# A mixed image and text block: the projections, copies and norms beside the scan in another order

## The chip, the cores and the metric

The kernel is written by hand for one core of a Trainium2 chip. A core has five engines that run side by side and signal each other through semaphores: TensorE (PE: matrix products into PSUM), VectorE (DVE), ScalarE (ACT: functions such as Exp and Silu from tables), GpSimd (POOL) and SyncE (SP), whose queue starts most DMA transfers. The metric is the time of one execution on the device, in microseconds (us).

## The reference

```python
h = tok(x)                                   # 16x16 patches -> 192 numbers, layer norm: (16, 64, 192)
h = concatenate([h, txt], axis=1)            # (16, 141, 192)
h = h + mamba_f(norm(h)) + flip(mamba_b(flip(norm(h))))
h = h + ffn(norm(h))                         # 8 experts, the best 2 of each token

def mamba(x):                                # 384 channels, 16 states
    u, z = split(x @ in_w.T)
    u = silu(causal_conv(u, 4 taps) + conv_b)
    dt, B, C = split(u @ xproj_w.T)          # 12, 16, 16
    delta = softplus(dt @ dt_w.T + dt_b)
    h_t = exp(delta_t * A) * h_(t-1) + delta_t * B_t * u_t     # for each channel and state
    y_t = sum over states of h_t * C_t  + u_t * D
    return (y * silu(z)) @ out_w.T

def ffn(x):
    score = relu(x @ Wr1.T + br1) @ Wr2.T + br2
    w = softmax over the best 2 scores of each token
    return sum over the 2 experts e of w_e * (relu(x @ W1_e.T + b1_e) @ W2_e.T + b2_e)
```

All data are float32. There are 16 x 141 = 2256 tokens, held as 24 tiles of 94 rows.

## The kernel before

**Stages.** The patch embedding and the first norm come first (up to about 93 us), then the scan iterations, then the router, the sorting of tokens by expert, and 43 tiles of 128 rows through the experts (from about 1033 us).

**Iterations.** The 16 sequences are taken as four groups of four, each group forward (d=0) and backward (d=1). That makes eight iterations `it` = 0 to 7. In each, `KI` = 12 units k are scanned: for each of the four sequences b = k // 3 three blocks m = k % 3 of 128 channels. The first group stands written out, the next two are a loop, the last stands written out again, as `group(g, ...)` of each engine.

**One unit.** `decay` (line 499, ScalarE) writes exp(delta * A) for 16 states in 16 instructions. `mult_b` (line 1080, VectorE) writes delta * u * B to PSUM. `scan` (line 1093, VectorE) is one instruction over 16 x 141 elements. `mult_c` multiplies by C, of the 16 states the first `CM` = 14 on GpSimd (line 1380) and two on VectorE (line 1099). `sum_states` (TensorE: lines 739 and 744) adds u * D and the 16 states in PSUM. After three units `finish` (line 1117, VectorE) multiplies the sum by silu(z).

**What stands between the units.** While iteration `it` is scanned, the other engines prepare iteration `it` + 1: `proj_u` and `proj_z` (line 656) and their copies by ScalarE (`copy_u` line 419, `copy_z` line 456); the causal convolution as products with diagonal matrices (`conv` line 691; the third block on VectorE, line 1061), whose matrices `conv_taps` (line 436) writes; `copy_conv` (442); `silu_u` (449) and `silu_z` (461); the projection to dt, B and C (`xproj` 702, `copy_dbl` 468); `dt_proj` (716, `copy_dt` 475); and softplus as `softplus_exp`, `softplus_ln` (488), `softplus_add` and `softplus_mult`. The output of iteration `it` - 1 is projected in two parts, `out_proj` (728), and added to the tokens `h` by `add_out` (1126). Most of these pass through the one PSUM buffer `pg`, so each product waits until the copy of the one ahead of it is done. The SP queue writes the rows of B and C to DRAM and loads them back, spread to all partitions, two sequences ahead.

**What sets the order.** Every engine works off its instructions in the order in which they are written. Which step stands at which k is a hand-written table in the form of `if k == ...` in each engine's `group`, with `next_inputs` and `next_inputs_late` on TensorE for what stands ahead of and behind the sum of unit k - 2. A step that waits holds up all that stand behind it on its engine. The decays have two buffers, so decay k may start when scan k - 2 has ended; the scan's output has three, so scan k needs the sum of unit k - 3.

**The last iteration** has nothing to prepare. Beside it the first 18 tiles of h are normed for the experts (`statistics`, `root`, `reciprocal_root`, `normalise_xa`), transposed (`turn_xa` line 757, `copy_xa` 554) and sent through the router (`router` 771, `relu_router` 562, `scores` 781), three tiles at a time as n = 0 to 5. The last six tiles (n = 6 and 7) follow after its end. `copy_scores` (1193) and `ranks` (1201 to 1205) prepare the choice of experts.

## Time and profile before

| | |
|---|---|
| median of 3 runs | 1282.67 us (1282.21 to 1283.02) |
| profiled execution, its own time | 1281.77 us |
| its span, first to last instruction | 1280.0 us |
| TensorE matmul, busy | 1026.3 us (80%) |
| VectorE | 1018.1 us (80%) |
| ScalarE | 765.2 us (60%) |
| GpSimd | 581.5 us (45%) |
| mean granted clock of TensorE | 0.893 of full speed |
| scan iterations, first scan to end of last sum | 93 to 979 us |

The page cuts the span into 40 slices of 32 us and gives for each the busy share in tenths, the granted clock of TensorE and what the DMA engines moved:

```profile
DVE  1775999799989989989998998999876655655552
PEclk8865988998998998998899999878799569999997
DMA  7140233222223222322222322232333712222223
```

Slices 3 to 31 hold the scan iterations. A busy share names no bound by itself: the question is on which engine the work follows without gaps, and what ends the gaps that are there. An execution's own time is about 1.8 us longer than its span.

### The profile page before, as it was taken

Reading aid. Unit: us, or ns where it says so; the run is one execution under the profiler, and the core shown is the slowest. Engines: PE = TensorE matmul, PEld = TensorE weight load, DVE = VectorE, ACT = ScalarE, POOL = GpSimd, SP = SyncE. Lnnn points to the kernel's source line nnn. Section 1 sums busy time; section 2 is a strip of 40 time slices with the busy share of each in tenths; the row PEclk is TensorE's granted clock in tenths of the full one; section 3 lists DMA queues with packets and bytes.
Section 4 is the critical chain, followed back from the end, with each engine's and each line's share of the span. In section 5 each row is a group of like instructions: output and inputs, shape, how many; then the busy total and the mean of one; then the engine's idle time right before and its main releaser. Section 6 shows DMA issues by size and latency. Waiting matters only on the chain.

```text
span 1280.0 us, 18601 instructions
## 1 busy us (share of the span) xinstructions
PE 1026.3 (80%) x6422; PEld 921.0 (72%) x6422; DVE 1018.1 (80%) x929; ACT 765.2 (60%) x2077; POOL 581.5 (45%) x275
## 2 busy tenths in 40 slices
PE   4867887896987888798798788876687469999994
PEld 3744776776777687787677678776577259999984
DVE  1775999799989989989998998999876655655552
ACT  0366897779588687877958868775461113333331
POOL 0002454454445545545454554543542156666663
PEclk8865988998998998998899999878799569999997
DMA  7140233222223222322222322232333712222223
GB/s 203 43 150 1 73 104 116 73 75 73 89 79 125 73 73 79 119 97 75 73 83 75 136 73 73 75 110 107 99 109 101 210 20 39 38 38 40 38 38 76
DMA packets 40500, 107.95 MB, mean 84 GB/s; under 512 B 9411, under 2 KB 27802, under 8 KB 32202
## 3 DMA queue, kind: packets, MB, share of 16 engines
q1 hardware_dynamic: 30766, 97.33, 23.0%
q0 software_dynamic: 8256, 8.64, 4.7%
q10 hardware_dynamic: 1403, 1.01, 0.3%
q8 instruction: 44, 0.72, 0.2%
q14 instruction: 31, 0.25, 0.1%
HBM read 97.74 MB, written 10.17 MB: 84 GB/s over the span
## 4 chain that ended last, share of the span: by engine, by line
issue 31%; POOL 21%; DVE 20%; PE 18%; ACT 5%; ACTq 2%; DMA 1%; POOLq 1%; DVEq 0%
POOL work L1380 14%; DVE work L1093 9%; PE px L744 6%; DVE px L1080 5%; PE pg L656 3%; POOL xp_w L1348 3%; POOL acts L1351 2%; PE pg L691 2%; ACTq L403 2%; ACT work L499 2%; PE pg L771 1%; DMA sums<-acts,xp_w 1%; POOL xp_w L1356 1%; POOL sums L1364 1%; PE pg L781 1%
## 5 line engine op out<-in xcount | busy, mean ns | idle before, releaser
L1380 POOL TENSOR_TENSOR work<-work 128x1974 f32<-128x1974 f32 x96 | 419.7, 4372 | 554.9 <-DVE work L1099 554.9
L1093 DVE TENSOR_TENSOR_SCAN work<-work,px 128x2256 f32<-128x2256 f32 x96 | 465.3, 4847 | 33.3 <-ACT work L499 31.5
L744 PE MATMUL px<-work,ident 128*128 128x141 f32 x3072 | 439.2, 306 | 61.2 <-POOL work L1380 61.2
L499 ACT ACTIVATE work<-acts,negA 128x140 f32<-128x140 f32 x1536 | 472.9, 399 | 16.8 <-DVE work L1093 16.3
L744 PEld LDWEIGHTS px<-work,ident 128*128 128x128 f32 x3072 | 428.8, 211 | 66.7 <-issue 66.6
L1080 DVE TENSOR_TENSOR px<-acts,work 128x2256 f32<-128x2256 f32 x96 | 241.2, 2513 | 3.1
L656 PE MATMUL pg<-xT,work 96*128 (+1 forms) x368 | 106.3, 435 | 27.7 <-ACT acts L456 13.2
L656 PEld LDWEIGHTS pg<-xT,work 96*128 96x128 f32 x368 | 71.7, 204 | 53.0 <-issue 37.0
L1364 POOL DMA_INDIRECT sums<-acts,xp_w x43 | 83.7, 1947 | 46.0 <-POOL xp_w L1356 35.8
L610 ACT ACTIVATE acts<-pg,acts 128x128 f32<-128x128 f32 x132 | 38.9, 365 | 105.8 <-PE pg L944 105.8
L935 PE MATMUL px<-acts 128*128 128x192 f32 x516 | 92.4, 329 | 0.0
L935 PEld LDWEIGHTS px<-acts 128*128 128x128 f32 x516 | 82.1, 190 | 2.1 <-ACT acts L610 0.3
L610 ACT ACTIVATE acts<-px,acts 128x128 f32<-128x128 f32 x126 | 37.1, 365 | 73.9 <-PE px L944 73.9
L1303 DVE COPY acts<-work 96x1536 f32 x43 | 41.5, 964 | 40.3 <-DVE acts L1320 37.7
L739 PE MATMUL px<-acts,diagD 128*128 128x141 f32 x192 | 45.7, 322 | 32.3 <-DVE acts L1117 32.3
L691 PE MATMUL pg<-upad,diag_conv 128*128 128x282 f32 x240 | 62.7, 414 | 6.6 <-ACT acts L442 5.7
L739 PEld LDWEIGHTS px<-acts,diagD 128*128 128x128 f32 x192 | 34.3, 204 | 46.2 <-DVE acts L1117 37.3
L944 PE MATMUL pg<-acts 96*128 96x128 f32 x528 | 64.7, 280 | 0.5 <-DVE acts L1311 0.5
L944 PEld LDWEIGHTS pg<-acts 96*128 96x128 f32 x528 | 63.8, 197 | 0.9 <-DVE acts L1311 0.9
L728 PE MATMUL pg<-out_w,acts 128*94 128x192 f32 x252 | 46.2, 340 | 21.3 <-DVE h L1126 16.9
L1351 POOL DMA_INDIRECT acts<-normalised,xp_w x43 | 46.3, 1077 | 35.1 <-POOL xp_w L1348 32.7
L691 PEld LDWEIGHTS pg<-upad,diag_conv 128*128 128x128 f32 x240 | 45.7, 195 | 21.8 <-ACT acts L442 8.9
(160 smaller groups left out, 1017.7 us busy)
## 6 DMA issues: line engine op xcount, KB each, us to landing
work<-bc_rows SPq DMA_DIRECT2D x64, 1128.0 KB, 8.4
work<-in_W2b SPq DMA_DIRECT2D x8, 579.0 KB, 10.1
work<-in_W1T SPq DMA_DIRECT2D x8, 576.0 KB, 9.6
work<-in_patches SPq DMA_DIRECT2D x1, 2304.0 KB, 16.8
out<-sums SPq DMA_DIRECT2D x1, 1692.0 KB, 7.0
sums<-h SPq DMA_DIRECT2D x1, 1440.0 KB
normalised<-acts SPq DMA_DIRECT2D x2, 480.0 KB
work<-in_patches SPq DMA_DIRECT2D x1, 768.0 KB, 8.2
```

The lines of the kernel that those rows point to most:

```text
L499: last = nc.scalar.activation(rows[:, n, t0:t1], delta[:, s, m, b * L + t0:b * L + t1], ACT.Exp, scale=negA[:, d, m, n:n + 1])
L610: last = nc.scalar.activation(mid[:, s % 2, f, :], pair[s % 2][:, bank, ST * (f - fs[0]):ST * (f - fs[0] + 1)], ACT.Relu, bias=w2[s % 2][: ...
L656: last = nc.tensor.matmul(dst[:, half, 0:HG], in_w[0:KD, d, c, 128 * m:128 * (m + 1)], xT[0:KD, c, bass.ds(g * GT + half * HG, HG)], start ...
L691: last = nc.tensor.matmul(dst[:, half, 0:HG], diag_conv[:, m, k, :], upad[:, m, 2 * half:2 * half + 2, o:o + L], start=(k == 0), stop=(k = ...
L739: nc.tensor.matmul(dst, diagD[:, d, m, :], us[:, d, m, b * L:(b + 1) * L], start=(m == 0), stop=False, skip_group_check=True)
L744: last = nc.tensor.matmul(dst, ident[:, :], X[:, k % 3, n * L:(n + 1) * L], start=False, stop=(n == NS - 1), skip_group_check=True)
L935: last = nc.tensor.matmul(px[:, 2 + s % 2, 0:D], mid[:, s % 2, f, :], w2[s % 2][:, D * f:D * (f + 1)], start=(f == 0), stop=(f == FM - 1))
L944: last = nc.tensor.matmul(pair[s % 2][:, 2 * f // FM, ST * (f % (FM // 2)):ST * (f % (FM // 2) + 1)], w1[s % 2][0:KD, c, 128 * f:128 * (f ...
L1080: nc.vector.tensor_tensor(by_state(inc), du[:, s, m, b * L:(b + 1) * L].unsqueeze(1).to_broadcast([128, NS, L]), by_state(bc[:, b % 2, 0, ...
L1093: nc.vector.tensor_tensor_scan(x, dec, add, 0.0, ALU.mult, ALU.add).then_inc(scan_d, 1)
L1364: pool.indirect_dma_start(acc, bass.IndirectOffsetOnAxis(to_now[:, s:s + 1], 0), ye[:, s], None, compute_op=ALU.add).then_inc(ye_st[s], 16)
L1380: nc.gpsimd.tensor_tensor(x, x, bc[:, b % 2, 1, 0:CM * L], ALU.mult).then_inc(hc_pool, 1)
```

## The change

Only the order of work and a few divisions of it are changed; the computation is the same.

- **Beside iterations 0 to 6:** the three z projections and copies go from k = 2 to 4 to k = 8 to 11, after the dt projections. The convolution's products and copies are one a step. `out_proj` of the iteration before moves from k=4 (ahead of the sum) to k=3 (behind it) with its first part, which waits for the second `copy_conv`; its second part stays behind the sum at k=4. `silu_u` goes from k=6 to k=5, `silu_z` from k=6 to k=11, and `copy_dbl`, `copy_dt` and the softplus steps are one unit earlier.
- **Iteration 0** has its own table: the last two z projections of iteration 0, its `silu_z` and the steps for iteration 1 are spread over k = 0 to 4.
- **Iteration 7:** `statistics` goes from k=2 to k=0, `add_out` from k = 4, 5 to 3, 4, and `turn_xa`, `router` and `scores` are one n a step.
- **The sum over states** has the states that VectorE multiplied (two) ahead of those of GpSimd (14). In the last unit of all GpSimd multiplies 6 states and VectorE 10.
- **The end:** `out_proj` of iteration 7 is split by what it needs: its first four tiles go ahead of the last unit's sum, and are added and normed first (three of them are n = 6); the last two tiles follow. The scores of n < 4 and of n >= 4 stand in two banks of `pg`.

```diff
+CM_LAST = 6
@@ ScalarE, group
-                        if begins(it) and k == 0:
-                            copy_z(0, 0, 1)
-                            copy_z(0, 0, 2)
-                            silu_z(0, 0)
-                            if k == 2:
-                                copy_conv(it + 1, e, e, 0)
-                                copy_conv(it + 1, e, e, 1)
-                            if k == 3:
-                                copy_z(it + 1, e, 0)
-                                copy_z(it + 1, e, 1)
-                            if k == 4:
-                                copy_z(it + 1, e, 2)
-                            if k == 6:
-                                silu_u(it + 1, e)
-                                silu_z(it + 1, e)
...
+            def first_steps(k, e):
+                if k == 0:
+                    copy_z(0, 0, 1)
+                if k == 1:
+                    copy_z(0, 0, 2)
+                    copy_u(1, 0)
+                    copy_u(1, 1)
+                if k == 2:
+                    copy_u(1, 2)
+                    first_tap(1, e, e)
+                    conv_taps(1, e)
...
+            def early_steps(it, k, e):
...
+                if k == 2:
+                    copy_conv(it + 1, e, e, 0)
+                if k == 3:
+                    copy_conv(it + 1, e, e, 1)
+            def late_steps(it, k, e):
+                if k == 5:
+                    silu_u(it + 1, e)
+                if k == 6:
+                    copy_dbl(it + 1)
...
+                if k == 11:
+                    copy_z(it + 1, e, 2)
+                    silu_z(it + 1, e)
@@ TensorE
+            def early_inputs(it, n, e, k, late):
...
+                if k == 3 and late:
+                    pe.wait_ge(c_cp, CP * (it + 2))
                     out_proj(it - 1, e, 0)
+                if k == 4 and late:
                     pe.wait_ge(h_add, 2 * it - 1)
                     out_proj(it - 1, e, 1)
+            def late_inputs(n, k, late):
+                if k == 5 and late:
                     xproj(*n)
...
+                if k >= 8 and k < 11 and late:
+                    proj_z(*n, k - 8)
+            def last_inputs(it, e, k, late):
...
+                if k >= 6 and not late:
+                    scores(k - 6)
+                    if k < 10:
+                        turn_xa(k - 4)
+                if 5 <= k < 11 and late:
+                    router(k - 5)
...
-            for k in (KI - 2, KI - 1):
-                sum_states(2 * NG - 1, 1, k)
-            out_proj(2 * NG - 1, 1, 0, pair[1])
-            out_proj(2 * NG - 1, 1, 1, px[:, 0:2, :])
...
+            sum_states(2 * NG - 1, 1, KI - 2)
+            pe.wait_ge(r_act, 6)
+            out_proj(2 * NG - 1, 1, 0)
+            sum_states(2 * NG - 1, 1, KI - 1, True)
+            out_proj(2 * NG - 1, 1, 1, pair[1])
+            turn_xa(6)
+            router(6)
+            scores(6)
+            turn_xa(7)
+            router(7)
+            scores(7)
```

**TensorE around the output projection.** Iteration 1 before, from the third z projection (line 656) to the first product of the sum of unit 3. Line 728 is `out_proj`, lines 739 and 744 are a sum.

```order
L656 MATMUL pg<-xT,work 128x282 [waits z_cp]
L656 MATMUL pg<-xT,work 128x282 x3
L728 MATMUL pg<-out_w,acts 94x192 [waits y_part,z_cp]
L728 MATMUL pg<-out_w,acts 94x192 x11
L739 MATMUL px<-acts,diagD 128x141
L744 MATMUL px<-work,ident 128x141 [waits hc_pool,hc_vec]
L744 MATMUL px<-work,ident 128x141 x15
L728 MATMUL pg<-out_w,acts 94x192 [waits h_add]
L728 MATMUL pg<-out_w,acts 94x192 x5
L739 MATMUL px<-acts,diagD 128x141 [waits y_part]
```

And now. Line 766 is `out_proj`, lines 778, 782 and 785 are a sum, and the rows begin with the end of the sum of unit 1.

```order
L785 MATMUL px<-work,ident 128x141 x13
L766 MATMUL pg<-out_w,acts 94x192 [waits y_part,c_cp]
L766 MATMUL pg<-out_w,acts 94x192 x11
L778 MATMUL px<-acts,diagD 128x141
L782 MATMUL px<-work,ident 128x141 [waits hc_vec]
L782 MATMUL px<-work,ident 128x141
L785 MATMUL px<-work,ident 128x141 [waits hc_pool]
L785 MATMUL px<-work,ident 128x141 x13
L766 MATMUL pg<-out_w,acts 94x192 [waits y_part,h_add]
```

The first part of `out_proj` stood ahead of the sum of unit 2 and waited for the copies of z (z_cp). It stands one sum earlier and waits for the copies of the convolution (c_cp). The second part still waits for the addition of the first part to h (h_add).

**ScalarE around Silu of u.** Iteration 1 before, from the decays at k=5 and 6 (line 499) to `copy_dbl` (line 468). Line 449 is `silu_u`, line 461 `silu_z`.

```order
L499 ACTIVATE work<-acts,negA 128x140 [waits scan_d]
L499 ACTIVATE work<-acts,negA 128x140 x15
L499 ACTIVATE work<-acts,negA 128x140 [waits scan_d]
L499 ACTIVATE work<-acts,negA 128x140 x15
L449 ACT_TABLE_LOAD [waits op_mm,conv_d]
L449 ACTIVATE acts<-acts 128x1692 [waits c_cp]
L461 ACTIVATE acts<-acts 128x1692 [waits z_cp]
L499 ACT_TABLE_LOAD
L499 ACTIVATE work<-acts,negA 128x140 [waits scan_d]
L499 ACTIVATE work<-acts,negA 128x140 x15
L468 ACTIVATE dbl<-pg 44x564 [waits bc_st,dt_mm,xp_mm]
```

And now, from decay 5 (line 507) on; line 457 is `silu_u`, line 476 `copy_dbl`.

```order
L507 ACTIVATE work<-acts,negA 128x140 [waits scan_d]
L507 ACTIVATE work<-acts,negA 128x140 x15
L457 ACT_TABLE_LOAD [waits op_mm,conv_d]
L457 ACTIVATE acts<-acts 128x1692 [waits c_cp]
L507 ACT_TABLE_LOAD
L507 ACTIVATE work<-acts,negA 128x140 [waits scan_d]
L507 ACTIVATE work<-acts,negA 128x140 x15
L476 ACTIVATE dbl<-pg 44x564 [waits bc_st,dt_mm,xp_mm]
```

`silu_u` with its table load stood behind decay 6 and stands ahead of it; it still waits for both parts of `out_proj` (op_mm). `silu_z` is no longer beside it.

**ScalarE in iteration 0.** Before, from decay 0 to decay 1: lines 456 `copy_z`, 461 `silu_z`, 419 `copy_u`, 436 the taps.

```order
L499 ACTIVATE work<-acts,negA 128x140 [waits aneg]
L499 ACTIVATE work<-acts,negA 128x140 x15
L456 ACTIVATE acts<-pg 128x564 [waits z_mm] x2
L461 ACT_TABLE_LOAD
L461 ACTIVATE acts<-acts 128x1692 [waits z_cp]
L419 ACTIVATE upad<-pg 128x4x141 [waits conv_mm,u_mm]
L436 ACTIVATE diag_conv<-ident,conv_w 128x128 [waits conv_mm]
L436 ACTIVATE diag_conv<-ident,conv_w 128x128 x7
L499 ACT_TABLE_LOAD
L499 ACTIVATE work<-acts,negA 128x140 x16
```

And now, from decay 0 to decay 2: lines 464 `copy_z`, 427 `copy_u`.

```order
L507 ACTIVATE work<-acts,negA 128x140 [waits aneg]
L507 ACTIVATE work<-acts,negA 128x140 x15
L464 ACTIVATE acts<-pg 128x564 [waits z_mm]
L507 ACTIVATE work<-acts,negA 128x140 x16
L464 ACTIVATE acts<-pg 128x564 [waits z_mm]
L427 ACTIVATE upad<-pg 128x4x141 [waits conv_mm,u_mm] x2
L507 ACTIVATE work<-acts,negA 128x140 [waits scan_d]
L507 ACTIVATE work<-acts,negA 128x140 x15
```

Between decay 0 and decay 1 there stood two copies of z, `silu_z`, a copy of u and the taps; now one copy of z stands there. Ahead of decay 2 stand another copy of z and two of u.

## Rows read from the trace of the kernel before

**Rows 1.** Waits of VectorE, 130 to 980 us: waiter, releaser: us, times, longest.
```profile
DVE acts L1117 <- PE px L744: 43.6, 11, 8.8
DVE work L1093 <- ACT work L499: 15.0, 11, 4.0
```

**Rows 2.** VectorE's timeline, iteration 3: start, length, line, count, [idle before, releaser].
```profile
425.68 4.85 DVE L1093 TENSOR_TENSOR_SCAN work<-work,px 128x2256 f32<-128x2256 f32 x1
...
460.63 4.85 DVE L1093 TENSOR_TENSOR_SCAN work<-work,px 128x2256 f32<-128x2256 f32 x1 [1.20 <-ACT work L499]
470.10 0.60 DVE L1117 TENSOR_TENSOR acts<-px,acts 128x423 f32<-128x423 f32 x1 [4.62 <-PE px L744]
470.62 0.94 DVE L1126 TENSOR_TENSOR h<-h,pg 94x768 f32 x1
...
482.25 4.84 DVE L1093 TENSOR_TENSOR_SCAN work<-work,px 128x2256 f32<-128x2256 f32 x1
...
532.78 4.85 DVE L1093 TENSOR_TENSOR_SCAN work<-work,px 128x2256 f32<-128x2256 f32 x1
```

**Rows 3.** TensorE's timeline of the same iteration.
```profile
461.82 4.14 PE L728 MATMUL pg<-out_w,acts 128*94 128x192 f32 x24 [0.73 <-ACT acts L456]
...
466.04 4.02 PE L744 MATMUL px<-work,ident 128*128 128x141 f32 x32
471.61 2.19 PE L728 MATMUL pg<-out_w,acts 128*94 128x192 f32 x12 [1.55 <-DVE h L1126]
...
495.94 6.55 PE L744 MATMUL px<-work,ident 128*128 128x141 f32 x32
```

**Rows 4.** ScalarE's timeline of the same iteration, around two table loads.
```profile
473.91 1.28 ACT L449 ACT_TABLE_LOAD   x1 [2.48 <-PE pg L728]
475.20 1.61 ACT L449 ACTIVATE acts<-acts 128x1692 f32<-128x1692 f32 x1
...
512.55 1.28 ACT L488 ACT_TABLE_LOAD   x1
```

**Rows 5.** VectorE's timeline, scans 0, 1 and 2 of iteration 0.
```profile
92.99 4.85 DVE L1093 TENSOR_TENSOR_SCAN work<-work,px 128x2256 f32<-128x2256 f32 x1 [1.89 <-ACT work L499]
...
112.05 4.85 DVE L1093 TENSOR_TENSOR_SCAN work<-work,px 128x2256 f32<-128x2256 f32 x1 [11.30 <-ACT work L499]
...
123.17 4.85 DVE L1093 TENSOR_TENSOR_SCAN work<-work,px 128x2256 f32<-128x2256 f32 x1 [3.36 <-ACT work L499]
```

**Rows 6.** ScalarE's timeline, iteration 0: a copy of z, and decay 1.
```profile
97.70 0.64 ACT L456 ACTIVATE acts<-pg 128x564 f32<-128x564 f32 x1 [4.28 <-PE pg L656]
...
107.02 4.94 ACT L499 ACTIVATE work<-acts,negA 128x140 f32<-128x140 f32 x16
```

**Rows 7.** TensorE's timeline, iteration 0: a projection.
```profile
93.57 4.10 PE L656 MATMUL pg<-xT,work 96*128 96x282 f32 x8 [6.19 <-ACT acts L456]
```

**Rows 8.** VectorE's timeline, iteration 7 and the end.
```profile
917.15 4.85 DVE L1093 TENSOR_TENSOR_SCAN work<-work,px 128x2256 f32<-128x2256 f32 x1 [4.05 <-ACT work L499]
...
950.92 4.85 DVE L1093 TENSOR_TENSOR_SCAN work<-work,px 128x2256 f32<-128x2256 f32 x1 [2.28 <-ACT work L499]
962.01 0.60 DVE L1117 TENSOR_TENSOR acts<-px,acts 128x423 f32<-128x423 f32 x1 [6.24 <-PE px L744]
...
965.31 4.84 DVE L1093 TENSOR_TENSOR_SCAN work<-work,px 128x2256 f32<-128x2256 f32 x1
...
1002.56 0.20 DVE L1193 TENSOR_TENSOR upad<-pg,acts 94x48 f32<-94x48 f32 x1 [10.37 <-PE pg L781]
```

**Rows 9.** TensorE's timeline: scores and router in iteration 7, a router at the end.
```profile
949.03 1.09 PE L781 MATMUL pg<-acts 96*94 96x8 f32 x12
949.97 2.12 PE L771 MATMUL pg<-xT,acts 96*96 96x282 f32 x8
...
993.35 4.07 PE L771 MATMUL pg<-xT,acts 96*96 96x282 f32 x8
```

**Rows 10.** Windows view, 50 us: busy us of PE, PEld, DVE, ACT, POOL; clock, DMA, GB/s.
```profile
450.00:500.00 50.00, 43.64 (x272) 38.22 (x271) 44.01 (x23) 40.55 (x112) 23.76 (x6) 0.94 0.28 95
```

More of the change, by code:

```diff
@@ L258, in router_in, with score_cols, by_pool @@
             return pair[1] if n == 7 else pg
-        SC = 288
+        def score_cols(n):
+            return pg[0:TP, n // 4, 2 * D + 3 * NE * (n % 4):2 * D + 3 * NE * (n % 4 + 1)]
+        def by_pool(it, k, last):
+            return CM_LAST if last and k == KI - 1 else CM
         def of_batch(x, b):
@@ L552, in copy_xa @@
+                        if not more:
+                            last_steps(k)
+                            continue
+                        if begins(it):
+                            first_steps(k, e)
+                        else:
+                            early_steps(it, k, e)
+                        late_steps(it, k, e)
             def copy_xa(n):
@@ L595, in _ @@
             group(NG - 1, True)
-            root(6, TP, 3 * GTILES, GTILES)
-            for n in (6, 7):
-                copy_xa(n)
-            for n in (6, 7):
-                relu_router(n)
+            root(6, TP, 3 * GTILES, 4)
+            copy_xa(6)
+            relu_router(6)
+            root(7, TP, NT - 2, 2)
+            copy_xa(7)
+            relu_router(7)
             act.wait_ge(top_in, 1)
@@ L788, in next_inputs @@
+            def early_inputs(it, n, e, k, late):
+                if k == 0 and not late:
                     proj_u(*n, 0)
[L789 removed]
+                if k == 0 and late:
+                    proj_u(*n, 1)
+                if k == 1 and not late:
                     proj_u(*n, 2)
[L791 to L797 removed]
@@ L1154, in group @@
                             normalise_xa(0, 3 * GTILES)
-                        if more and k == 10:
+                        if more and k == 9:
                             softplus_add(it + 1, e)
@@ L1163, in group @@
                             conv(it + 1, e, e)
-                        if more and k == 10:
+                        if more and k == 9:
                             softplus_mult(it + 1, e)
-                        mult_c(it, k)
+                        mult_c(it, k, not more)
             conv(0, 0, 0)
```

260 lines of the change are left out of this document (128 added, 132 removed).

## The prediction

> **What bounds the kernel now.** I read four views, in this order. The page says that VectorE and TensorE are each busy for about 80% of the span, which names no bound. So I took the waits of VectorE over the eight scan iterations: nearly all its idle time stands in two rows [rows 1]. The one is the gate product of line 1117 waiting for TensorE's sum over states (43.6 us), the other the scan of line 1093 waiting for the decays of ScalarE (15.0 us after 130 us, and more before). Then VectorE's timeline over one iteration: between two iterations' first scans lie 107.10 us, of which VectorE idles 1.20 and 4.62 us [rows 2]. The rest, 101.3 us, is its own work without a gap. **VectorE bounds the scan iterations, and what a new order of the other engines can give is VectorE's idle time and no more.** I call the iterations 0 to 7, the units of work in each k = 0 to 11, and S(k) the start of scan k; a plain unit is 7.7 us long (scan 4.85, product with B 2.5, its part of the product with C 0.45).
>
> Third, I followed the 4.62 us back. The product of line 1117 at k=4 needs the sum over states of unit 2. TensorE comes to that sum only after the first output projection (461.82, 4.14 us), which waits for ScalarE's last copy of z, which stands behind decay 4 [rows 3]. The sum then starts at 466.04 and VectorE goes on at 470.10, 4.6 us late [rows 2, 3]. Fourth, the ends: in iteration 0 scan 1 waits 11.30 and scan 2 waits 3.36 us [rows 5], and in iteration 7 there are waits of 4.05, 2.28 and 6.24 us, and 37.25 us pass from the last scan at 965.31 to the last scores at 1002.56 [rows 8].
>
> **The change part by part.** The sum is made against the profiled execution's own time, 1281.77 us (0.9 below the median of 1282.67, or 0.07%).
>
> *Iterations 1 to 6.* VectorE's present idle time in them: 43.6 less the two of the last iteration (6.24 and 8.82) is 28.5, six of these being waits of 4.6; 15.0 less 4.05 and 2.28 and about 1.1 of iteration 0 is 7.6. Together 36 us, or 6.0 each. The z projections and copies go from k=2..4 to k=8..11, and the first output projection moves one step earlier, to stand behind the second convolution copy. I laid each engine's new order out over the durations of the rows. TensorE then has, between S(1) and S(4): sum, convolution, sum, convolution, sum, output projection, sum; it ends the sum of unit 2 about 1 us ahead of the product at k=4. So the 4.6 us goes, and the wait of 1.20 us at k=4 also, since only one copy now stands between two decays.
>
> What is late next is k=6. The second output projection still waits for the addition to h at k=4 (470.62, 0.94 us), starts at 471.61 and takes 2.19 [rows 2, 3]. Now Silu of u waits for it in step 5, ahead of decay 6 and not behind it. Counted from the same addition: table load at 473.91 (1.28), Silu 1.6, table load 1.28, decay 4.94 [rows 4, 6] ends at 483.0. Scan 6 now starts at 482.25 [rows 2]. That is a wait of 0.8 us if TensorE runs at its full 2.4 GHz. But TensorE stands idle for 2.5 to 5 us ahead of this projection, and after such gaps the trace has the same 32 matmuls of a sum at 6.55 instead of 4.02 us [rows 3]; then the projection takes up to 4.1, and the wait is 2.7. Two other places have only half a microsecond in hand: the sum of unit 5, which now has a dt projection ahead of it that waits for ScalarE's copy at k=7, and the sum of unit 11 behind the third u projection at k=1. A sum at the low clock costs about 1 to 2 us there. I take a remainder of 2.1 us an iteration (0.8 to 2.7 at k=6, of which 1.4; 0.7 for the other two): **gain 36 - 6 x 2.1 = 23.5 us**, with 31 (0.8 left) and 12 (4 left) as ends.
>
> Two ScalarE table loads (2.6 us) are added to each iteration, since Silu of z no longer runs beside Silu of u. They stand in step 11, behind k=9 where VectorE has 3.7 us of extra work; by my layout decay 0 of the next iteration still ends 3 us ahead of its scan. Cost nothing; without that cover 2.6 x 6 = 16 us. The softplus steps one unit earlier are hidden by the same slack, and GpSimd's queue and SP's loads keep their order.
>
> The trace shows a table load of 1.28 us that starts with no idle time behind the decays [rows 4]. *The Trainium skill (ScalarE: Activation LUTs, What ACT_TABLE_LOAD costs) puts beside the load a drain of some 1.38 us, 2.66 us a switch. By that, the two switches between the output projection and decay 6 would cost 2.8 us more, and the sum would be 16 us higher. No row here shows the drain, so I do not count it.*
>
> *Iteration 0.* Decay 1 now stands behind one copy and not behind two copies of z, Silu of z with two table loads, a copy of u and eight tap writes. Decay 0 ended at 92.9, so with a copy (0.6) and 4.94 decay 1 is done at 98.5 instead of 112.0, and scan 1 starts at 100.7: 11.3 earlier [rows 5, 6]. Then the chain of z, u and u projections comes ahead of decay 2: each is 4.10 us at the low clock [rows 7] and a copy 0.64 [rows 6]. From 93.6: projection to 97.7, copy to 99.05, projection to 103.2, copy to 103.9, projection to 108.1, copy 108.8, decay 2 to 113.75. Scan 2 starts there, 9.4 us ahead of 123.17. Scan 3 at 124.0 has its decay in time, and scan 4 waits under 1 us, where 1.1 was waited twice before. **Gain 10.5 us**, ends 9 and 13 (projections at full clock would be 2.1 each).
>
> *Iteration 7.* The statistics move from k=2 to k=0, the additions to h one step earlier, and transposes, router and scores are one a step. The wait of 4.05 goes: the xT copies no longer stand in pairs ahead of decay 6. But from k=6 on TensorE has in each step scores 1.1, a transpose of six short matmuls (under 0.7), a sum of 4.4 and a router of 2.1 [rows 3, 9], and it waits some 1 us for the relu between router and scores: 9.2 us against VectorE's 7.7. The product at k=7 comes out 3.0 us late, the one at k=10 2.4 late; the sum of unit 2 behind the late output projection at the low clock costs 2.1, and two decays 1.3. That is 8.8 us of waits in place of 12.6 (4.05, 2.28, 6.24) [rows 8]. **Gain 4 us**, ends 0 and 9.
>
> *The end.* Moving 8 of 14 states of the last unit to VectorE costs it 1.2 us and takes 2.5 from GpSimd; both are covered, since TensorE is 5 us behind then. The first part of the output (four of six tiles) is now projected, added and normed ahead of the last sum, and the last part has two tiles. By my layout the last scores come 33 us after the last scan at full clock and 41 at the low one, against 37.25 [rows 8], because the two routers now run one after the other with a square root between them, and a router takes 4.07 us at the low clock and 2.12 at full [rows 9]. **Gain 1 us**, ends +4 and -3.5.
>
> From the last scores on nothing is changed. The expert weights are asked for some 4 us later after the last scan than before, and by the page's slices the DMA has fallen silent well before the first of them is read; I cost that at nothing, and every microsecond beyond that cover would add one.
>
> Sum: 23.5 + 10.5 + 4 + 1 = 39 us, 1281.8 - 39 = **1242.5 us**.
>
> **The rivals.** *Clean:* TensorE's work is spread more evenly, so it stays at full clock at the tight places. Then 0.8 us is left an iteration (gain 31), iteration 0 gives 12, the last 8, the end 4: 55 us, 1227. For it: 43.64 us busy and a granted clock of 0.94 in a stretch of 50 us [rows 10]. Against it: the gap ahead of the second output projection stays.
>
> *Low clock at the tight places:* 4 us stay in each iteration (gain 12), iteration 0 gives 9, the last 1, the end -3.5: 19 us, 1263. For it the sum of 6.55 us in the middle of an iteration, and the gaps in step 11, where TensorE has no work but a sum. *The Trainium skill (TensorE: Matmul & The Clock Gate, Part 1: The HAM clock gate) says that TensorE falls back to 1.2 GHz when it has stood idle and returns after sustained work; the 6.55 against 4.02 us agrees.* The table drain, if it were there, would end at 1259 and has 2 in 100 of this case.
>
> *TensorE becomes the bound (slower):* it is busy 43.64 us in 50 at a clock of 0.94 [rows 10], some 90 us an iteration, and between two low-clock stretches everything is in series with ScalarE's copies. At the low clock a sum is 1.6 times as long [rows 3] and a projection 1.9 times [rows 9], so with half of an iteration at the low clock TensorE needs some 90 x 1.35 = 121 us, 14 more than the 107 now: 6 x 14 = 84 less the 15 of both ends, 1351. It decides from a fifth to a quarter of the work at the low clock (90 x 1.18 = 107). Against it: the new order leaves TensorE no more idle than the old.
>
> **Chances.** Forecast 0.50 (1234 to 1252 by itself), clean 0.22, low clock at the tight places 0.20, TensorE bound 0.03, and 0.05 for a gain smaller than 19 us, with no change in 0.03 of it. The range of 1225 to 1261 leaves out the lower half of the clean case, the upper half of the low-clock case and the rest, 2 in 10. Faster by over 0.2% 0.94, within 0.2% (2.6 us, about what a measurement of this kernel can tell from no change) 0.03, slower 0.03.
>
> **What would show it.** VectorE's waits over iterations 1 to 6 should fall from 36 to about 13 us, the product at k=4 should wait for nothing, and scan 6 should wait 1 to 3 us for ScalarE behind Silu of u. Scan 1 of iteration 0 should start near 100.7 and scan 2 near 113.8, behind three projections. In iteration 7 the products at k=7 and k=10 should wait for TensorE. From the last scan to the last scores it should be 33 to 41 us. A wait at k=4 that stays, a wait of over 5 us anywhere in iterations 1 to 6, or a granted clock below 0.8 there would make the prediction wrong.

## The result: 1271.12 us, and the profile after

| | before | after |
|---|---|---|
| median | 1282.44 us (1282.11 to 1283.02, 4 runs) | 1271.12 us (1269.42 to 1271.97, 4 runs) |
| profiled execution | 1281.77 us | 1269.42 us |
| its span | 1280.0 us | 1267.5 us |
| mean granted clock | 0.893 | 0.885 |

The ratio is 0.9927, with an interval of 0.9907 to 0.9947. The change gains 11.3 us. The forecast was 39 us with a range from 21 to 57, so the sign was right, and the time lies 10 us outside the range. In a second set of six runs the changed kernel came to 1271.00 us, with a ratio of 0.9936 [0.9910, 0.9963].

Where the time went, from the starts of the scans in the two profiled executions:

| stretch | before | after | difference | forecast |
|---|---|---|---|---|
| start to scan 0 of iteration 0 | 93.0 | 90.6 | -2.4 | 0 |
| iteration 0 | 116.7 | 105.1 | -11.6 | -10.5 |
| iterations 1 to 6 | 644.0 | 639.9 | -4.1 | -23.5 |
| iteration 7, to its last scan | 111.6 | 114.3 | +2.7 | -4 |
| last scan to last scores | 37.3 | 36.7 | -0.6 | -1 |
| to the end | 277.4 | 280.9 | +3.5 | 0 |

The first row moves without a cause in the change: over the changed kernel and its variants below, scan 0 starts between 89.3 and 93.5 us. The last row does not. It is 277.4 us in both traces of the old order (the kernel before, and the control with the same filler below) and 279.6 to 283.6 in all nine of the new. In the stretch of the experts TensorE waits for gathered rows of tokens 8.2 and 8.3 us in the old order and 10.2 to 12.4 in the new. Why the same code waits longer there stays open. Three rows missed, the one of iterations 1 to 6 by 19 us, iteration 7 by 7 and the end by 3.5.

The waits of VectorE over iterations 1 to 6 before (195 to 835 us), waiter, releaser, us, times, longest, are of the view of [rows 1]:

```profile
DVE acts L1117 <- PE px L744: 28.3, 8, 4.6
DVE work L1093 <- ACT work L499: 7.6, 8, 1.2
```

And after, in the same view and stretch:

```profile
DVE acts L1165 <- PE px L785: 18.8, 12, 4.8
DVE work L1140 <- ACT work L507: 14.4, 6, 2.5
```

Six waits of 4.6 us are gone. In their place stand twelve for a late sum, 1.6 us each, and six for a decay, 2.4 each. VectorE's timeline of iteration 3 (scan 0 at 409.02) answers to [rows 2]:

```profile
423.04 0.60 DVE L1165 TENSOR_TENSOR acts<-px,acts 128x423 f32<-128x423 f32 x1 [1.50 <-PE px L785]
...
448.90 0.57 DVE L1165 TENSOR_TENSOR acts<-px,acts 128x423 f32<-128x423 f32 x1
...
463.56 4.85 DVE L1140 TENSOR_TENSOR_SCAN work<-work,px 128x2256 f32<-128x2256 f32 x1 [2.45 <-ACT work L507]
...
476.75 0.60 DVE L1165 TENSOR_TENSOR acts<-px,acts 128x423 f32<-128x423 f32 x1 [0.68 <-PE px L785]
```

The product at k=4 (448.90) waits for nothing, as forecast. The waits now stand at k=1, 6 and 7, the three places that the prediction named. TensorE's timeline of the same iteration shows why they are as long as they are; it answers to [rows 3]:

```profile
415.08 2.92 PE L698 MATMUL pg<-xT,work 96*128 x8 [2.51 <-ACT upad L427]
...
418.27 1.15 PE L782 MATMUL px<-work,ident 128*128 128x141 f32 x4
419.21 3.79 PE L785 MATMUL px<-work,ident 128*128 128x141 f32 x28
...
442.80 0.65 PE L782 MATMUL px<-work,ident 128*128 128x141 f32 x4
...
450.39 3.87 PE L766 MATMUL pg<-out_w,acts 128*94 128x192 f32 x12 [3.56 <-DVE h L1174]
...
469.54 1.21 PE L755 MATMUL pg<-dbl,dt_w 12*128 12x282 f32 x4 [2.60 <-ACT acts L483]
...
472.08 4.63 PE L785 MATMUL px<-work,ident 128*128 128x141 f32 x28
```

In front of each of the three places TensorE stood idle for 2.5 to 3.6 us, and what follows is long: the third projection of u and the sum behind it, the second output projection, and the sum behind the dt projection (that projection itself, at 1.21 us, is not). The second output projection takes 3.87 us where it took 2.19 [rows 3]. The same piece of line 782 takes 1.15 us at k=1 and 0.65 at k=3. The windows view of the same trace, over that projection, shows a granted clock (first number behind the counts) of 0.54:

```profile
450.40:454.10 3.70, 3.70 (x13) 3.33 (x14) 3.70 (x3) 0.00 (x0) 0.91 (x1) 0.54 0.00 0
```

Before, over the same projection, it was 1.00:

```profile
471.60:473.80 2.20, 2.19 (x14) 2.18 (x15) 2.20 (x1) 0.00 (x0) 0.00 (x0) 1.00 0.02 7
```

So TensorE worked there at its lower level of 1.2 GHz and not at 2.4. ScalarE's timeline shows the rest of the path to scan 6, and answers to [rows 4]:

```profile
454.36 1.28 ACT L457 ACT_TABLE_LOAD   x1 [8.06 <-PE pg L766]
...
457.29 1.28 ACT L507 ACT_TABLE_LOAD   x1
458.58 4.94 ACT L507 ACTIVATE work<-acts,negA 128x140 f32<-128x140 f32 x16
```

From 450.39 on nothing has slack: projection, load, Silu, load and decay end at 463.5, 2.45 us late.

Iteration 0 went as laid out. VectorE's timeline answers to [rows 5], with scans 0, 1 and 2:

```profile
90.60 4.85 DVE L1140 TENSOR_TENSOR_SCAN work<-work,px 128x2256 f32<-128x2256 f32 x1 [1.90 <-ACT work L507]
...
98.28 4.85 DVE L1140 TENSOR_TENSOR_SCAN work<-work,px 128x2256 f32<-128x2256 f32 x1
...
111.10 4.85 DVE L1140 TENSOR_TENSOR_SCAN work<-work,px 128x2256 f32<-128x2256 f32 x1 [5.06 <-ACT work L507]
```

Scan 1 waits for nothing, and scan 2 comes 20.5 us behind scan 0 (forecast 20.8). It stands behind the projections of [rows 7], which take 4.10 us each as they did there.

In iteration 7 the product at k=7 waits 5.23 us, and scan and product at k=10 wait 3.55 and 5.04, all for TensorE. TensorE's timeline there, one step of it, answers to [rows 9]:

```profile
906.88 1.25 PE L824 MATMUL pg<-acts 96*94 96x8 f32 x12 [0.96 <-ACT acts L603]
907.99 1.16 PE L800 MATMUL pg<-ident,acts 94*96 94x94 f32 x6
908.93 0.73 PE L778 MATMUL px<-acts,diagD 128*128 128x141 f32 x2
909.46 1.15 PE L782 MATMUL px<-work,ident 128*128 128x141 f32 x4
910.40 3.95 PE L785 MATMUL px<-work,ident 128*128 128x141 f32 x28
914.18 2.06 PE L815 MATMUL pg<-xT,acts 96*96 96x282 f32 x8
917.21 1.34 PE L824 MATMUL pg<-acts 96*94 96x8 f32 x12 [0.96 <-ACT acts L603]
```

From scores to scores it is 10.3 us, against VectorE's 7.7 and the forecast's 9.2.

### The profile page after: what moved, and what is told of

The parts are those of the page before. It is cut to its first block and busy times, and to the rows that moved or that the text cites. A ratio compares the mean times of both kernels' runs of the same rounds, so it can differ in the third digit from the quotient of the medians.

```text
span 1267.5 us, 18512 instructions
## 1 busy us (share of the span) xinstructions
PE 1036.4 (82%) x6422; PEld 933.5 (74%) x6422; DVE 1020.9 (81%) x938; ACT 779.6 (62%) x2092; POOL 583.4 (46%) x275
## 3 DMA queue, kind: packets, MB, share of 16 engines
q10 hardware_dynamic: 1403, 1.01, 0.3%
## 5 line engine op out<-in xcount | busy, mean ns | idle before, releaser
L785 PE MATMUL px<-work,ident 128*128 128x141 f32 x2672 | 371.3, 300 | 5.2 <-POOL work L1434 5.2
L785 PEld LDWEIGHTS px<-work,ident 128*128 128x128 f32 x2672 | 364.7, 206 | 6.5 <-POOL work L1434 6.0
L698 PE MATMUL pg<-xT,work 96*128 (+1 forms) x368 | 117.6, 471 | 39.6 <-ACT upad L427 16.8
L698 PEld LDWEIGHTS pg<-xT,work 96*128 96x128 f32 x368 | 76.6, 218 | 65.5 <-issue 47.3
L1418 POOL DMA_INDIRECT sums<-acts,xp_w x43 | 87.9, 2043 | 44.8 <-POOL xp_w L1410 34.9
L778 PE MATMUL px<-acts,diagD 128*128 128x141 f32 x192 | 49.8, 347 | 44.4 <-DVE acts L1165 44.4
L778 PEld LDWEIGHTS px<-acts,diagD 128*128 128x128 f32 x192 | 39.6, 226 | 63.0 <-DVE acts L1165 50.7
L766 PE MATMUL pg<-out_w,acts 128*94 128x192 f32 x276 | 59.5, 381 | 27.9 <-DVE h L1174 27.9
L782 PE MATMUL px<-work,ident 128*128 128x141 f32 x400 | 78.3, 329 | 0.0
L766 PEld LDWEIGHTS pg<-out_w,acts 128*94 128x94 f32 x276 | 52.2, 193 | 32.0 <-DVE h L1174 29.3
L782 PEld LDWEIGHTS px<-work,ident 128*128 128x128 f32 x400 | 68.7, 231 | 0.0
## 6 DMA issues: line engine op xcount, KB each, us to landing
work<-in_W2b SPq DMA_DIRECT2D x8, 579.0 KB, 10.5
work<-in_W1T SPq DMA_DIRECT2D x8, 576.0 KB, 10.2
```

What stands on the lines that cost most here:

```text
L698: last = nc.tensor.matmul(dst[:, half, 0:HG], in_w[0:KD, d, c, 128 * m:128 * (m + 1)], xT[0:KD, c, bass.ds(g * GT + half * HG, HG)], start ...
L766: last = nc.tensor.matmul(dst[0:TP, o // 2, D * (o % 2):D * (o % 2) + D], us[:, d, m, TP * j:TP * (j + 1)], out_w[:, d, m, :], start=(m == ...
L778: nc.tensor.matmul(dst, diagD[:, d, m, :], us[:, d, m, b * L:(b + 1) * L], start=(m == 0), stop=False, skip_group_check=True)
L782: nc.tensor.matmul(dst, ident[:, :], X[:, k % 3, n * L:(n + 1) * L], start=False, stop=False, skip_group_check=True)
L785: end = nc.tensor.matmul(dst, ident[:, :], X[:, k % 3, n * L:(n + 1) * L], start=False, stop=(n == cm - 1), skip_group_check=True)
L1418: pool.indirect_dma_start(acc, bass.IndirectOffsetOnAxis(to_now[:, s:s + 1], 0), ye[:, s], None, compute_op=ALU.add).then_inc(ye_st[s], 16)
```

## The experiments

The theory after the result: the waits of iterations 1 to 6 are made by TensorE's low clock at three places that have no slack, behind gaps of 2.5 to 3.6 us. The rivals: the order itself (each step has too much in series, whatever the clock), or the place of Silu of u alone. Iteration 7 is an account of its own. All kernels are the changed kernel with one edit unless said otherwise. Each ratio is to the kernel before of the same set: 1280.91 us for the first four, 1279.48 for four others, 1280.13 for the control.

**The third projection of u behind the sum.**

```diff
@@ TensorE
-                if k == 1 and not late:
+                if k == 1 and late:
                     proj_u(*n, 2)
@@ ScalarE
                 if k == 1:
                     copy_u(it + 1, 1)
+                if k == 2:
                     copy_u(it + 1, 2)
                     first_tap(it + 1, e, e)
-                if k == 2:
                     copy_conv(it + 1, e, e, 0)
```

> The changed kernel, with the third u projection of iterations 2 to 7 put behind the sum over states at k=1 and not ahead of it, and ScalarE's copy of it with the first tap moved from step 1 to step 2. In the changed kernel VectorE's product at k=1 waits 1.5 to 4.8 us for the sum of unit 11 in each of iterations 1 to 6, 13.8 us in all. Theory order (the projection stands in front of the sum and waits for ScalarE's copy): that wait goes, 11 to 14 us faster, near 1258. Theory clock (the wait is there because TensorE's clock has fallen, wherever the projection stands): the sum and the convolutions are still slow, the wait moves to k=2 to 4 and under 5 us are gained.

Measured: 1266.28 us, ratio 0.9886 [0.9852, 0.9919], some 5 us under the changed kernel. The wait at k=1 is gone in all six iterations. But the waits of VectorE over 195 to 835 us are:

```profile
DVE work L1140 <- ACT work L507: 15.0, 7, 2.8
DVE acts L1165 <- PE px L785: 14.0, 7, 2.3
```

The late sums are now at k=7, 2.1 to 2.3 us each where they were 0.6 to 1.7. TensorE's timeline shows the same dt projection as above, now at 2.24 us, and the projection ahead of Silu of u at 4.15:

```profile
447.30 4.15 PE L766 MATMUL pg<-out_w,acts 128*94 128x192 f32 x12 [3.88 <-DVE h L1174]
...
466.75 2.24 PE L755 MATMUL pg<-dbl,dt_w 12*128 12x282 f32 x4 [2.08 <-ACT acts L483]
```

So moving the projection is enough to take away the wait at k=1; the next run shows that the clock alone takes away most of it, too. The gain expected from it did not come: 13.8 us of waits were removed and only some 5 showed in the time. The dt projection is at 2.24 us in all six iterations, where in the changed kernel it is in one, and the second output projection at 4.15 in five of them, where it was 3.56 to 3.87. Here an edit of the order that leaves gaps ahead of these pieces moved the loss.

**Matmuls that nobody reads, in the gaps.** A small matmul into columns that are free, 18 times ahead of the second output projection (its output is 32 partitions by 88 columns), and 12 times each ahead of the third projection of u and the second dt projection (128 by 88). All work of the kernel stays.

```diff
+            def fill(dst, count):
+                for _ in range(count):
+                    nc.tensor.matmul(dst, ident[:, 0:dst.shape[0]], ident[:, 0:88], start=True, stop=True, ...)
...
                 if k == 1 and not late:
+                    fill(px[:, 5, 424:512], 12)
                     proj_u(*n, 2)
...
                 if k == 4 and late:
+                    fill(pg[96:128, 1, 400:488], 18)
                     pe.wait_ge(h_add, 2 * it - 1)
                     out_proj(it - 1, e, 1)
...
                 if k == 7 and not late:
+                    fill(px[:, 5, 424:512], 12)
                     dt_proj(*n, 1)
```

> The changed kernel with matmuls that nobody reads put into three gaps of TensorE in iterations 1 to 6: 18 (32 columns wide) ahead of the wait of the second output projection, 12 ahead of the third u projection at k=1 and 12 ahead of the second dt projection at k=7. They compute nothing of the output. Theory clock: the second output projection falls from 3.87 to 2.2 us, the wait at k=6 from 2.4 to 0.8 us, the one at k=1 from 1.5 to 4.8 to under 0.5, the one at k=7 from 0.7 to 0: 3 to 3.5 us an iteration, 18 to 21 us in all, near 1251. Theory order: the durations stay and the time is that of the changed kernel, 1271, or longer where fillers reach past the gap.

Measured: 1249.93 us, ratio 0.9752 [0.9716, 0.9788], 21 us under the changed kernel. TensorE's timeline of iteration 3 (line 831 is the filler):

```profile
409.13 2.14 PE L698 MATMUL pg<-xT,work 96*128 x8
...
439.13 2.92 PE L831 MATMUL pg<-ident 128*32 128x88 f32 x36
442.82 2.19 PE L766 MATMUL pg<-out_w,acts 128*94 128x192 f32 x12 [0.78 <-DVE h L1182]
```

And the windows view over the same projection, and over iterations 1 to 6 (620.4 us, where the changed kernel has 639.9 with a clock of 0.91):

```profile
442.80:444.90 2.10, 2.08 (x13) 2.07 (x14) 2.10 (x1) 0.00 (x0) 0.00 (x0) 1.00 0.00 0
```

```profile
196.30:816.70 620.40, 564.77 (x3806) 510.29 (x3805) 603.84 (x296) 510.21 (x1351) 315.47 (x72) 0.96 0.26 91
```

Nothing of the order is changed, TensorE has more to do, and the kernel is 1.7% faster. Scan 6 waits 0.77 to 0.83 us in all six iterations, which is the 0.8 that the prediction gave for the full clock. All waits of the six iterations come to 13.9 us, 2.3 each. The clock is the cause of 19 of the 33 us, and this run shows it. Two places kept more than was expected. At k=1 it is 2.85 us in iteration 4, where TensorE first stands idle for 2.17 us with the releaser "issue", and 0.98 in the first. At k=7 it is 0.74 to 0.87, where 0 was expected: the twelve matmuls take 2.9 us, and the dt projection follows them without a gap, so they may hold it up themselves.

**Silu of u one unit later again.** The steps from `silu_u` to the softplus stand at k = 6 to 10, the z projections at k = 9 to 11.

```diff
-                if k == 5:
-                    silu_u(it + 1, e)
                 if k == 6:
-                    copy_dbl(it + 1)
+                    silu_u(it + 1, e)
...
-                if k == 5 and late:
-                    xproj(*n)
                 if k == 6 and late:
+                    xproj(*n)
+                if k == 7 and late:
                     dt_proj(*n, 0)
...
-                if k >= 8 and k < 11 and late:
-                    proj_z(*n, k - 8)
+                if k in (9, 10) and late:
+                    proj_z(*n, k - 9)
+                if k == 11 and not late:
+                    proj_z(*n, 2)
```

> The changed kernel with Silu of u and all that hangs on it (the projection to dt, B and C, the dt projections, softplus) one unit later again, where they stood before the change; the z projections and copies stay late, in k=9 to 11. Theory: the 2.4 us that scan 6 waits in each iteration are Silu of u standing ahead of decay 6 behind the second output projection; they go (14 us in six iterations). The two waits at k=1 stay. If nothing else comes, 1257; but z now crowds into k=10 and 11 ahead of decay 0 of the next iteration, with under 1 us in hand, so I expect 5 to 14 us faster than the changed kernel. Rival: the wait of 2.4 us is taken over by one at k=7 or k=0 of the same size and the time is unchanged.

Measured: 1291.76 us, ratio 1.0077 [1.0044, 1.0109], slower than both kernels. The wait at k=6 is gone, but the waits over 195 to 850 us have grown elsewhere:

```profile
DVE acts L1166 <- PE px L784: 30.9, 6, 5.2
DVE work L1141 <- ACT work L507: 18.2, 6, 3.6
```

The rows of TensorE and ScalarE ahead of iteration 4 (its scan 0 is at 530.06) show the third z projection and its copy:

```profile
516.07 4.10 PE L697 MATMUL pg<-xT,work 96*128 x8 [4.64 <-ACT acts L464]
520.21 0.64 ACT L464 ACTIVATE acts<-pg 128x564 f32<-128x564 f32 x1 [4.28 <-PE pg L697]
```

Scan 0 of each iteration from 1 on waits 2.9 to 3.6 us for its decay, which stands behind this copy and Silu of z with its two table loads. The product at k=1 waits 5.0 to 5.2 for a sum that stands behind the third projection of u (4.10 us long in iteration 3, behind a gap of 5.55). I had expected a gain of 5 to 14 us and missed this: the steps at k = 8 to 11 had no room for one more. The six waits for ScalarE at k=6 are a price of the new order that buys room at the end of the iteration.

**Scores and transposes behind the sum, iteration 7.**

```diff
-                if k >= 6 and not late:
+                if k >= 6 and late:
                     scores(k - 6)
                     if k < 10:
                         turn_xa(k - 4)
```

> The changed kernel with the scores and the transpose of each step of iteration 7 behind the sum over states and not ahead of it, so that ScalarE's relu runs beside the sum. In the changed kernel a step of TensorE there takes 10.4 us, and VectorE waits 15.2 us in the iteration (5.2 at k=7, 3.6 and 5.0 at k=10). Theory order (TensorE's serial chain of router, relu, scores, transpose, sum sets the step): the step falls by 1 to 1.4 us and the sum comes 3.4 us earlier in its step: 5 to 9 us faster. Rival (TensorE's total work is the bound there): the sum is only moved within the step, and 0 to 2 us are gained.

Measured: 1261.98 us, ratio 0.9845 [0.9811, 0.9878], 9 under the changed kernel, of which the profiled execution shows 6.6 in this iteration (114.3 to 107.7 us). The waits of VectorE from 835 to 945 us:

```profile
DVE work L1140 <- ACT work L507: 7.7, 4, 2.8
DVE acts L1165 <- PE px L785: 0.9, 1, 0.9
```

In the changed kernel TensorE is the releaser there for 14.8 us. Here the relu no longer stands in series ahead of the sum, and over the whole iteration the granted clock is 0.83 where it was 0.79. What is late now is the decay, which on ScalarE stands behind the copy of the transpose. This part of the loss falls from 15.2 to 8.6 us by order alone; how much of that is the series and how much the clock was not separated.

**The changed kernel again, and the fill of one gap alone.** In the second set the changed kernel was run beside its variants. 

> The changed kernel itself, once more, on the same chip as the three below, so that they can be set against it. About 1271, and in iterations 1 to 6 again 30 to 34 us of waits at k=1, 6 and 7.

Measured: 1271.00 us, with 32.3 us of waits at the same places. One of them is another: the product at k=7 of iteration 1 waits 0.63 us, where it waited 1.69.

```diff
                 if k == 4 and late:
+                    fill(pg[96:128, 1, 400:488], 18)
                     pe.wait_ge(h_add, 2 * it - 1)
```

> The changed kernel with the 18 unread matmuls ahead of the second output projection alone; they compute nothing of the output. Theory clock, place by place: the projection falls to 2.2 us and the wait at k=6 from 2.4 to 0.8 us, 10 us in six iterations; the waits at k=1 stay as they are (13 to 14 us in all), since TensorE idles again before them. About 1261. Rival (one filler keeps the clock up for the whole iteration): the waits at k=1 fall too and the time comes near the 1250 of the kernel with all three fillers.

Measured: 1254.88 us, ratio 0.9804 [0.9761, 0.9848], 16 us under the changed kernel beside it. The waits over 195 to 835 us:

```profile
DVE acts L1171 <- PE px L785: 13.2, 9, 2.2
DVE work L1146 <- ACT work L507: 4.8, 6, 0.8
```

The wait for the decay falls from 14.8 to 4.8 us, the 10 that were expected. Some 4 us more came at k=1 and 7 (17.5 to 13.2), most of it in iteration 4, where the product at k=1 waits 1.81 us and not 4.97. So neither theory is quite right: the fill acts beyond its place, but far from the 1250 of the rival. How a filler at k=4 helps a sum of the next iteration stays open.

**The same filler in the kernel before.** A control, with the 18 matmuls ahead of the same projection:

```diff
                 if k == 4 and prev:
+                    fill(pg[96:128, 1, 400:488], 18)
                     pe.wait_ge(h_add, 2 * it - 1)
                     out_proj(it - 1, e, 1)
```

> The kernel before, with the same 18 matmuls that nobody reads ahead of its second output projection (k=4, behind the sum), a control for the run that put them into the changed kernel and gained about 16 us. Theory (the low clock costs time only where the new order has put a projection with no slack behind it): in the kernel before this projection already ran at 2.19 us behind a gap of 1.55 us, and nothing that VectorE waits for in the next 8 us hangs on it, so the time stays within 3 us of the kernel before, and the waits at k=4 (4.6 and 1.2 us) stay. Rival (more TensorE work raises the clock everywhere, whatever the order): waits for late sums shrink too and the time falls by 8 us or more.

Measured: 1281.20 us against 1280.13, ratio 1.0006 [0.9989, 1.0023]. The waits over 195 to 840 us stay:

```profile
DVE acts L1123 <- PE px L744: 28.2, 7, 4.6
```

So more matmuls as such do nothing: at this place the projection had run at the full level without them, and no wait elsewhere shrank. The fill pays where a piece with no slack would otherwise run at the low clock, and at this place it is the new order that has such a piece.

**The parts together.** Scores behind the sum, u behind the sum, and 18 and 6 fillers:

> The changed kernel with the third u projection behind the sum at k=1, with the scores and transposes of iteration 7 behind the sum, 18 unread matmuls ahead of the second output projection and 6 ahead of the second dt projection. By the single gains: k=1 13.8, k=6 10, k=7 0 to 4, iteration 7 some 7: 31 to 35 us below the changed kernel, near 1238. Iterations 1 to 6 should keep 0.8 us of wait at k=6 and at most 1 at k=7. Rival: the place of the projection leaves the k=7 wait at 2.1 as it was in the run with that edit alone, and 1247 is the end.

Measured: 1244.29 us, ratio 0.9720 [0.9676, 0.9764], 27 us under the changed kernel and not the 31 to 35 expected. Scan 6 keeps 0.8 us in four iterations but waits 2.01 in iterations 4 and 5. In iteration 4 the addition to h ends at 545.57, and the projection that needs it starts only at 546.86, right behind the last filler. A filler that ends too late costs what it was to save.

And with 9 fillers ahead of the third projection of u instead of moving it:

```diff
                 if k == 1 and not late:
+                    fill(px[:, 5, 424:512], 9)
                     proj_u(*n, 2)
...
                 if k == 4 and late:
+                    fill(pg[96:128, 1, 400:488], 18)
...
                 if k == 7 and not late:
+                    fill(px[:, 5, 424:512], 6)
...
-                if k >= 6 and not late:
+                if k >= 6 and late:
                     scores(k - 6)
```

> The changed kernel with the three fillers (18, 9 and 6 matmuls that nobody reads: the last two shorter, so that they end inside their gaps) and with the scores and transposes of iteration 7 behind the sum; the third u projection stays ahead of the sum at k=1. All-filler run 1250 less 7 of iteration 7 less some 0.8 us an iteration at k=7: 1238 to 1243. Theory order at k=1: it keeps a wait of about 3 us in iteration 4, where the loop begins anew, which the kernel above does not have.

Measured: 1243.12 us, ratio 0.9716 [0.9679, 0.9753], at the upper edge of what was expected. The product at k=1 of iteration 4 waits 1.64 us, not some 3. The two kernels cannot be told apart. Both beat both kernels above, by 27 to 28 us the changed one of the same set and by 35 to 36 the kernel before. The waits over 195 to 835 us of the second (the 2.7 is at k=7 of iteration 2, where the sum ran at the low level in spite of the six matmuls; in iterations 4 to 6 that wait is gone):

```profile
DVE acts L1173 <- PE px L785: 7.6, 6, 2.7
```

## Why the prediction was wrong

**What bounds the kernel: right.** VectorE's own work in iterations 1 to 6 is 101.1 us each after ((639.9 - 33.3) / 6) and 101.3 before. Nearly all of the gain there is idle time, as the prediction had it: VectorE is busy for 604.1 us of these iterations after and for 604.7 before.

**Iterations 1 to 6: the step that failed.** VectorE's waits there should have fallen "from 36 to about 13 us" and are 33.3. The prediction removed 36 us of idle time and put back "a remainder of 2.1 us an iteration". The first half came true: 4.6 us at k=4 and the 1.2 ahead of it are gone. The remainder is 5.5 us an iteration (33.3 / 6), and that is a gain of 4.1 (the starts of the scans) where 23.5 were forecast. Its terms:

- k=6: taken 1.4 between 0.8 and 2.7, measured 2.20 to 2.51. The chain was laid out right, and both ends of the bound hold (0.77 to 0.83 with the gap filled). I took a value between them, and in the changed kernel the piece runs near its low end every time (3.56 to 3.87 us in all six iterations).
- k=7: measured 0.63 to 0.69 in five iterations and 1.69 in one, 0.84 in the mean, from 0.7 for this and k=1 together.
- k=1: measured 1.50 to 1.93 in four iterations, 2.55 in the first and 4.75 in the fourth, 2.3 in the mean. I had said myself that a sum at the low clock costs 1 to 2 us there, and then booked less than half of one.

The term at k=1 has a second part, the gap in front of it. ScalarE's timeline before, around scan 0 of iteration 3 (425.68), shows decay 1 and a copy of u:

```profile
422.82 4.95 ACT L499 ACTIVATE work<-acts,negA 128x140 f32<-128x140 f32 x16 [1.49 <-DVE work L1093]
430.30 0.64 ACT L419 ACTIVATE upad<-pg 128x564 f32<-128x564 f32 x1 [2.53 <-PE pg L656]
```

And after, around scan 0 at 409.02:

```profile
409.48 4.93 ACT L507 ACTIVATE work<-acts,negA 128x140 f32<-128x140 f32 x16
414.32 0.62 ACT L427 ACTIVATE upad<-pg 128x564 f32<-128x564 f32 x1
```

Decay 1 began 2.9 us ahead of scan 0 and now begins 0.5 behind it, since the copies of z and Silu of z now stand in step 11. The copy was free for TensorE's result before; now TensorE's projection is done at 412.6 and its copy stands behind the decay until 414.32, so the third projection comes behind a gap of 2.51 us. "Cost nothing" for what went to step 11 was right for decay 0, which ends 3.2 us ahead of its scan (forecast 3), and wrong one decay later. The run with Silu of u at k=6, which fills the end of the iteration further, had 5.2 us at this place. In iteration 4 the first projection of u also starts late, behind 1.49 us with the releaser "issue", at a point where the loop begins its second pass. That this belongs to the loop was not tried.

The three low-clock terms have one mistake in common. I priced them between the full and the low clock, as though the slow case came in part of the iterations. In the changed kernel a wait of the low-clock size comes at k=6 in all six and at k=1 in all six. With the fillers the remainder is 2.3 us, near the 2.1 that I forecast as the mean. That they agree is chance: the prediction had only 0.8 left at the full clock, all of it at k=6, and the other 1.5 stand at k=1, most of it in iteration 4, and at k=7, where the filler may be the reason. The rival "low clock at the tight places", with 4 us left and 1263 as its time, named the mechanism and was itself 1.5 us an iteration too small.

**A row misread.** The prediction says that a sum takes 6.55 in place of 4.02 us "after such gaps", meaning 2.5 to 5 us. The sum of 6.55 us at 495.94 stands behind a much shorter gap, which [rows 3] does not show:

```profile
495.30 0.84 PE L739 MATMUL px<-acts,diagD 128*128 128x141 f32 x2 [1.10 <-DVE acts L1117]
```

The granted clock over 495.9 to 500.0 is 0.50, so it was the low level, but 1.10 us of idle time stood right ahead of it (and 0.82 ahead of the projection before). Read rightly, the row says that a short gap is enough at times, which speaks for the low-clock case and not for the middle.

**The clock page.** *The Trainium skill (TensorE: Matmul & The Clock Gate, Part 1: The HAM clock gate) has TensorE fall back to 1.2 GHz when it stands idle and return after sustained work.* The trace agrees, with 0.54 of full speed over the projection behind a gap of 3.56 us and 1.00 behind a filled one. Believing it, I still weighed it as one case of several.

**Table loads: no drain, as taken.** The two added loads stand in step 11 (390 to 402 us). ScalarE's timeline shows the first of them right behind a copy, with no idle time:

```profile
396.01 0.62 ACT L464 ACTIVATE acts<-pg 128x564 f32<-128x564 f32 x1
396.64 1.28 ACT L469 ACT_TABLE_LOAD   x1
```

The Silu behind it starts at 397.94, as the load ends.

**Iteration 0: right** in size (11.6 for 10.5) and in place.

**Iteration 7: wrong in sign.** The step of TensorE, taken at 9.2 us, is 10.3. Its terms were scores 1.1 (1.17 to 1.43), a transpose "under 0.7" (1.16), a sum of 4.4 (5.2 to 5.4; 908.93 to 914.18 in the rows above), a router 2.1 (2.06) and a wait of 1 (0.96). Two terms, transpose and sum, were taken from the full clock, and they stand behind the gap of 0.96 us for the relu. Over the sum, 908.9 to 914.3, the granted clock was 0.79. A step longer than VectorE's by 2.6 us and not 1.5 adds up from unit to unit: 13.8 us of TensorE's waits at k = 7 and 10 in place of 5.4; the product at k=4 waits 1.0 for the forecast 2.1, and the decays cost 0.5 for 1.3. The wait of 4.05 us at k=6 is gone.

**The end: right,** 36.7 us of a forecast 33 to 41. Beyond the last scores the prediction booked nothing, and 3.5 us came. Its reason was that nothing is changed there and that the DMA has time to spare for the weights; both traces of the old order against all nine of the new say that the stretch did get longer, by 2 to 6 us, with the cause open.

## What to carry to other kernels

When work is moved so that a stretch has no slack left, look for idle time of TensorE in front of each piece on that stretch, and price the piece at the low level, whole and not as an average: at the costliest place here it ran low in all six iterations. A gap that cannot be closed can be filled with matmuls that nobody reads. It was worth 21 us in the changed kernel for three places, where the piece behind is waited for, and nothing in the kernel before for one where it is not. The fill has to end before the piece could start, or it makes the piece late. In this kernel a step with a wait for another engine inside (router, relu, scores) did better behind the sum that is waited for.

## What was not expected of the hardware

- TensorE is busy for 548.0 of 639.9 us in the six iterations, and the mean granted clock reads 0.91 (0.93 before). Still the second output projection ran at the low level each time (3.56 to 3.87 us, and 2.19 in the kernel before). A mean clock near 0.9 says nothing of the pieces that matter.
- The length of the gap right ahead of a piece does not tell its level. The second dt projection of the changed kernel took 1.21 us behind gaps of 2.57 to 2.70 in five iterations and 2.24 behind a shorter one, 2.38, in iteration 1. With the third projection of u moved it took 2.24 behind 1.01. In the repeated run of the changed kernel it took 1.21 in iteration 1, too: the same piece of the same kernel came at either level.
- Fillers that write only 32 output partitions did as well as those with 128: the pieces behind them took 2.19 and 2.14 us, both their full-clock times.
- More work on TensorE (3806 matmul records in the six iterations of the first filled kernel, 3301 in the changed one) made the kernel faster by 1.7%.
